# The lower parts of every second weight group move from GpSimd to VectorE in the second dense half

**Profiler page.** The page is one execution under the profiler, slowest core; times in us unless marked ns, Lnnn a source line. Parts: engine busy times, 40 slices in busy tenths (PEclk is TensorE's granted clock), DMA queues, the critical chain, the costliest instruction groups (busy, mean ns, idle before and its releaser), DMA issues.

```text
span 417.4 us, 6444 instructions
## 1 busy us (share of the span) xinstructions
PE 363.9 (87%) x1884; PEld 292.1 (70%) x1884; DVE 341.1 (82%) x720; ACT 274.3 (66%) x387; POOL 227.6 (55%) x251
## 2 busy tenths in 40 slices
PE   6766877999999999997989979678799899998982
PEld 5445755878888877873779979677588676766751
DVE  5998969898888999973869969665589988997985
ACT  3237844687778867682845636344579888898781
POOL 3679307788887877413981000000158888888840
PEclk9899999999999999996989989999999999999997
DMA  8800076999999886894558999999899899998852
GB/s 223 346 2 0 11 224 190 261 262 274 268 281 256 222 219 194 227 218 132 183 149 248 341 348 312 317 298 305 249 217 226 182 211 217 216 213 199 202 126 75
DMA packets 66673, 90.23 MB, mean 216 GB/s; under 512 B 8274, under 2 KB 47378, under 8 KB 66644
## 3 DMA queue, kind: packets, MB, share of 16 engines
q1 hardware_dynamic: 43396, 72.05, 63.9%
q0 software_dynamic: 4096, 8.40, 8.3%
q10 hardware_dynamic: 19152, 9.44, 7.7%
HBM read 74.52 MB, written 15.34 MB: 215 GB/s over the span
## 4 chain that ended last, share of the span: by engine, by line
PE 36%; POOL 17%; DVE 15%; DMA 12%; issue 8%; ACT 7%; SPq 4%; POOLq 0%; DVEq 0%; ACTq 0%
POOL arena L728 13%; PE ps L1571 13%; PE ps L1584 7%; PE ps L1717 6%; PE ps L1736 5%; PE ps L1593 4%; DVE ps L1123 4%; POOL w_lo L690 4%; DMA arena<-combine_scratch 4%; DVE g_lo L1129 3%; SPq L539 2%; DMA expert_rows<-work 2%; ACT arena L909 2%; DVE arena L1087 2%; ACT ps L848 2%
## 5 line engine op out<-in xcount | busy, mean ns | idle before, releaser
L728 POOL DMA_INDIRECT arena<-expert_rows,y_idx x64 | 63.2, 988 | 97.7 <-DMA expert_rows<-proj_sb 79.8
L848 ACT ACTIVATE ps<-ps 128x1024 f32<-128x1024 f32 x80 | 80.7, 1008 | 34.8 <-PE ps L1571 33.2
L1129 DVE TENSOR_TENSOR g_lo<-ps,g_hi 128x1024 fp32r<-128x1024 f32 x81 | 98.2, 1213 | 1.3 <-ACT g_hi L861 1.3
L861 ACT ACTIVATE g_hi<-ps 128x1024 fp32r<-128x1024 f32 x81 | 82.5, 1019 | 14.9 <-DVE ps L1123 14.9
L720 POOL DMA_INDIRECT dispatched<-xn,row_idx x64 | 62.1, 970 | 35.0 <-DVE row_idx L1186 18.0
L1123 DVE TENSOR_TENSOR ps<-ps,arena 128x1024 f32<-128x1024 f32 x44 | 54.2, 1231 | 17.2 <-ACT ps L848 11.5
L690 POOL TENSOR_TENSOR w_lo<-w_raw,w_hi 128x384 fp32r<-128x384 f32 x52 | 52.4, 1029 | 26.7 <-ACT w_hi L878 26.6
L1571 PE MATMUL ps<-h_hi,w_hi 128*128 128x512 f32 x162 | 53.5, 411 | 9.0 <-DVE g_lo L1129 7.2
L1593 PE MATMUL ps<-g_lo,w_hi 128*128 128x512 f32 x162 | 52.2, 404 | 3.8 <-DVE g_lo L1129 3.7
L1584 PE MATMUL ps<-g_hi,w_hi 128*128 128x512 f32 x162 | 51.5, 400 | 2.9 <-ACT g_hi L861 2.8
L1584 PE MATMUL ps<-g_hi,w_lo 128*128 128x512 f32 x162 | 51.1, 396 | 0.0
(11 more groups left out here) (223 smaller groups left out, 595.1 us busy)
## 6 DMA issues: line engine op xcount, KB each, us to landing
arena<-combine_scratch SPq DMA_DIRECT2D x88, 256.0 KB, 4.3
w_raw<-experts SPq DMA_DIRECT2D x35, 384.0 KB, 6.2
h2T<-combine_scratch SPq DMA_DIRECT2D x48, 256.0 KB, 4.7
xn<-combine_scratch SPq DMA_DIRECT2D x24, 256.0 KB
arena<-experts SPq DMA_DIRECT2D x36, 128.0 KB, 3.6
expert_rows<-work ACTq DMA_DIRECT2D x18, 256.0 KB, 4.7
h2T<-experts SPq DMA_DIRECT2D x20, 128.0 KB, 3.5
expert_rows<-wmod_sb ACTq DMA_DIRECT2D x9, 256.0 KB, 4.5
```

The costliest lines, as they stand in the source:

```text
L728: pool.indirect_dma_start(out=y_back(n, n + 1), out_offset=None, in_=y_rows[:, :], in_offset=bass.IndirectOffsetOnAxis(ap=y_idx[:, q, k:k ...
L848: act.activation(slot(z), slot(z), ACT.Silu).then_inc(silu_done, 1)
L861: act.activation(g_hi[:, k % RING, :].rearrange("p (b n) -> p b n", b=2), slot(z), ACT.Copy).then_inc(hi_ready, 1)
L1129: dve.tensor_tensor(g_lo[:, k % RING, :].rearrange("p (b n) -> p b n", b=2), slot(z), g_hi[:, k % RING, :].bitcast(F32).rearrange("p (b n) ...
```

**Timings so far.**

| what | value |
|---|---|
| time, median of 3 runs | 419.07 us (415.32 to 419.23) |
| the profiled execution | 419.39 us |
| its span | 417.4 us |
| busy in the span: TensorE matmul, VectorE, ScalarE, GpSimd | 87%, 82%, 66%, 55% |
| mean granted TensorE clock | 0.974 of full speed |

**Reference program.**

```
logits = x @ router_w.T + expert_bias
top_w, top_idx = top_k(sigmoid(logits), 8);  top_w = 2.5 * top_w / (sum(top_w) + 1e-9)
combine[t, e] = top_w where e is chosen, else 0
h1 = silu(einsum('th,eih->eti', x, w_gate))            # INTER = 64, HIDDEN = 128
routed = einsum('eti,ehi->th', h1 * combine.T[:, :, None], w_down)
shared = silu(x @ w_gate_shared.T) @ w_down_shared.T
out = x + gb * (routed + shared)
```

**Patch.** The lower parts of groups 18, 20, 22, 24 and 26 are made by VectorE in one subtraction of 128x768, placed after the last pair of the group that lies two before (p = 5, 11, 17, 23, 29) and ahead of that pair's `add_back`. GpSimd keeps groups 19, 21, 23 and 25 and, ahead of each, waits until the VectorE group before it is counted. VectorE's subtraction waits for the `w_hi` of its group and for the count of the groups before it.

```
+LO_BY_VECTOR = (18, 20, 22, 24, 26)
...
             def weights_lo(group):
+                if group in LO_BY_VECTOR:
+                    return
                 pool.wait_ge(w_hi_ready, group - HI_BY_ACT + 1)
+                if group - 1 in LO_BY_VECTOR:
+                    pool.wait_ge(w_split, group)
                 half = WG * P
...
+            def weights_lo(group):
+                dve.wait_ge(w_hi_ready, group - HI_BY_ACT + 1)
+                dve.wait_ge(w_split, group)
+                s, (raw, _) = group % RING, weights_at(group, True)
+                dve.tensor_tensor(w_lo[:, s, :], w_raw[:, raw, :], w_hi[:, s, :].bitcast(F32), ALU.subtract
+                                  ).then_inc(w_split, 1)
...
                     pair(i, k, i == TURNS - 1 and k == BODY - 1, True)
+                    if k % WG == WG - 1 and WG * i + k // WG + 2 in LO_BY_VECTOR:
+                        weights_lo(WG * i + k // WG + 2)
                     at = BODY * (i - DRAIN_TURN - 1) + k - BACK_FROM - 2
```

**Effect.** Change in run time: -1.1%.

The changed kernel takes 413.6 us in the median of 20 runs, the kernel before 416.29 in the median of 20; the ratio is 0.989 with a 95% interval of 0.9858 to 0.9921. By that ratio the change is 4.6 us (3.3 to 5.9) faster. The forecast was 415.2 against 419.07, a ratio of 0.9908. The profiled execution after took 413.51 us, its span 411.7.

The account below looks back on a forecast made before the run. GpSimd's fetches and subtractions were taken to bound the second half. Gains of 2.4 from inner(11) on, 1.03 at p = 7 and 0.5 at the end, less 0.06, made 3.9 us: 415.2 on the median's scale, range 411 to 418.8.

Parts of the forecast that it names:

- What bounds the kernel: Second half: GpSimd's visits, 9.66 us per group against TensorE's 8.37, make ScalarE wait 9.7 us for fetched rows.
- GpSimd's relief and the price of the moved subtraction: Second half: GpSimd's two-visit period falls from 19.31 to 17.4 us; each subtraction on VectorE adds 0.87.
- The predicted starts: GpSimd's four remaining subtractions, at p = 7, 13, 19, 25, would start at about 319.7, 337.4, 355 and 373 us.
- The bursts: After p = 11, 17, 23, 29, moved subtraction plus add_back on VectorE cost TensorE 0.80 us each, 3.2 in all.
- The formula B - 0.81: B us of other VectorE work between a gated_lo and the next gate costs TensorE B - 0.81, or nothing.
- 0.87 alone, put at 0.06: After p = 5, a moved subtraction with no add_back following, 0.87 us on VectorE, costs TensorE 0.06.
- Do the fetches keep up: yes: Second half: GpSimd's 17.4 us per six pairs stays under the new pace of 18.1, median landing 4.7 us.
- The second rival: Fetches stay the bound: ScalarE still waits for rows in pairs needing a visit's last fetch; 418.1 us, chance 0.15.
- Collisions: GpSimd's remaining subtractions block add_back: at p = 7 cost 1.04 instead of 2.07; at p = 13, 19, 25, 0.3 each.
- `finish_sparse`: After p = 21, its two steps on VectorE, 2.06 us, lose their cover and cost TensorE 1.25.
- The end: ScalarE's wait of 0.94 us before the last silu falls away; 0.5 counted as gain.
- The transfers: Transfers as the limit: given no chance apart from the second rival, as TensorE keeps its pitch at DMA share 0.96.

Follow-up runs that it names:

- e1: Changed kernel with VectorE's five moved subtractions cut to 8 of 768 columns, waits and GpSimd's work kept; ratio 0.9862 to the kernel before.
- e2: Against the changed kernel: GpSimd makes all nine lower parts again, VectorE repeats the same five into an unused tile; ratio 0.9984 to the kernel before.
- e9: Changed kernel with only half the columns of the second half's combine loads; one traced run, inner(3) to inner(35) 94.85 us.
- e11: As e7, with only half of the combine columns loaded; one traced run, inner(3) to inner(35) 92.49 us.
- e5: Changed kernel with eight fetches instead of six in GpSimd's visit 1, so two fetches ahead; ratio 0.9865 to the kernel before.
- e10: Changed kernel, two fetches ahead, VectorE's moved subtractions cut to 8 columns, half the combine columns loaded; one traced run, inner(3) to inner(35) 92.70 us.
- e4: Changed kernel with VectorE taking groups 19, 21, 23, 25 and GpSimd the other five; ratio 0.9883 to the kernel before.
- e7: Changed kernel with VectorE taking groups 19, 21, 23, 25 and GpSimd two fetches ahead; ratio 0.9846 to the kernel before.
- e8: Changed kernel with all nine lower parts made by VectorE, GpSimd left with only fetches; ratio 0.9893 to the kernel before.
- e12: Changed kernel with GpSimd's remaining subtractions in one instruction of 768 columns instead of two halves; inner(3) to inner(35) 94.97 us.

**Why the prediction came out right, point by point.**

- **What bounds the kernel: right.** Both halves of it were tried: taking GpSimd's work away gives the gain (e1, with hardly any work added to VectorE, has it too), adding VectorE's without that gives nothing (e2).
- **GpSimd's relief and the price of the moved subtraction: right.** The pitch is 0.87, as worked out. From one subtraction of GpSimd to the next it is 17.8, 17.7 and 18.9 us, the last two with waits for `w_hi` of 0.33 and 0.87; without these 17.8, 17.4 and 18.1, where 17.4 was forecast (bounds 17.2 and 18.0). The predicted starts, 319.7, 337.4, 355 and 373, are all late by about the 1.2 us by which the second half began earlier, but for the last.
- **The bursts: right in kind, too small in size.** The term was 0.80 each; e9, in which nothing else is there, shows 1.02, 1.01, 0.61 and 0.95, 3.6 in all instead of 3.2. The formula B - 0.81 gave 0.66. Its 0.81 is 0.52 of idle time and 0.29 by which `g_lo` is ahead of TensorE. The rows of `inner(14)`, `(20)` and `(32)` wait 0.17 for `g_lo`, so before these bursts the 0.29 was already used up; with the 0.52 alone the cost is 1.49 - 0.52 = 0.97, measured 0.95 to 1.02. The row of `inner(26)` has no such wait, and there the whole formula holds: 1.49 - 0.81 = 0.68, measured 0.61. So also in e11, where 0.87 alone, put at 0.06, cost 0.34 to 0.42 behind rows that wait 0.17: 0.87 - 0.52 = 0.35. That ScalarE's `w_hi` one pair earlier uses up the 0.29, as the prediction feared, is likely but was not tried by itself. And saving the bursts by themselves would not win these microseconds: in e1 the losses at `inner(15)` and `(21)` stay.
- **"Do the fetches keep up: yes" is the step that failed.** It compared pitches, 18.1 against 17.4. But GpSimd's visit now starts from `w_hi` of p = 3v + 1, and the quartet that ends with its fourth fetch is wanted at p = 3v + 5, four pairs or 11.2 us later. From the rows: subtraction at 318.51, fourth fetch at 324.87 lasting 1.40, its rows there at 330.33; 11.8 us. A loop that takes longer than the pairs it is given stalls whatever the mean pitch; 3.1 us of waits stayed. (The second rival, too, looked for them behind the last fetch of a visit, not behind the fourth.) It cost little, because the bursts stood in the same pairs: the extra is about 0.5 us, at `inner(33)` (1.46 against e9's 0.95). This is luck, not foresight.
- **Collisions: the sum too large, with errors of both signs.** Forecast 1.04 at p = 7 and 0.3 at each of the other three, 1.94; measured 0.09 at `inner(11)`, 1.02 at `inner(17)`, 0.05 and 0.01 at `inner(23)` and `(29)`, 1.17. At p = 7 the assumption failed that the `add_back` stands through both halves; at p = 13 it did stand (2.08 us), and there was no room made already. The gain at p = 7 was luck: the `add_back` began 0.63 us after GpSimd's subtraction where it had begun 0.36 ahead of it, and nothing in the prediction told that the order would turn.
- **`finish_sparse`: right**, 1.25 forecast, 1.29 measured, and 1.29 to 1.30 in e1, e2, e5 and e10, 1.28 in e9. In e4, e7, e8 and e11, where a moved subtraction stands after p = 20, the pair before, it is 1.46.
- **The end:** 0.83 gained after `inner(35)` instead of 0.5; ScalarE's wait for rows there is gone, as forecast, but no run separates it from the rest of the end.
- **The transfers, given nothing apart from the second rival:** right only in so far as the changed kernel has no wait for a combine load. They are part of the 11.8 us loop above: in e9, with half of the combine loads, a fetch lands after 3.1 us instead of 4.8 at the median and all 3.1 us of waits for rows are gone, though the stretch is only 0.5 us shorter, as the bursts remain. And they are what comes next. With the fetches ahead, e7 waits 5.2 us for combine loads, and cutting these by half takes the stretch from 95.61 to 92.49.

The sum: a gain of 3.66 in the stretch and 0.83 behind it is 4.5 in the profiles, against 3.9 forecast and 4.6 (3.3 to 5.9) by the ratio of the runs. That these agree is in part luck. From `inner(11)` on the loss was forecast to go from 7.75 to 5.35, a gain of 2.4, and went to 6.03 (395.42 - 322.43 - 66.96), a gain of 1.72; up to `inner(11)` a gain of 0.97 was forecast and 1.94 came. The second made up for the first. No variant that computes everything is clearly faster than the change: e5 (0.9865) and e7 (0.9846) have intervals that overlap its own.

**What to carry to other kernels.**

Check a relief against the loops that it leaves, not only against mean pitches: find the wait that starts the relieved engine's work, add up to the point where its result is wanted, and compare with the pairs in between. Two causes in the same pair hide one another, so a removal that gains nothing doesn't show that the removed thing was free; remove both, and see that each alone brings the loss back. When several engines are within a few per cent of one another, as TensorE, VectorE, GpSimd and the transfers here, look for the next bound close behind the one removed.

**What the runs showed of the hardware that I had not expected.**

Whether a VectorE instruction with two SBUF inputs gets in between two GpSimd subtractions issued back to back depends on when it begins. In the changed kernel, e1, e9 and e10, `add_back`s that began 0.55 to 0.87 us after the first half of 128x384 came through (0.63 us after, at 319.14 against 318.51: 0.94 us long; 0.55 after in e1, at 333.92 against 333.37: 1.04); those that began 0.46 us or less after it, or ahead of it, were held until both halves were done (0.46 after, at 336.74 against 336.28: 2.08; 0.42 after in e1, at 370.28 against 369.86: 2.13; 0.33 ahead in e10, at 333.34 against 333.67: 2.89). The 2.91 us of the earlier trace rows, too, belong to an `add_back` that by its record began 0.36 us ahead of GpSimd's subtraction (320.35 against 320.71) and was yet held, over two instructions; so they bear out that the two engines exclude each other, not that the one whose record starts first goes first. Whether GpSimd takes the interface before its recorded start, or VectorE's record starts before it asks, no run shows. One subtraction of 768 columns took 1.85 us, two of 384 took 1.99.

The Trainium skill, page SBUF — State Buffer, section Who interferes with whom, says that the instruction that issues first holds the shared interface for its whole length. e12 agrees within one instruction (the `add_back` ends 0.54 us after GpSimd's); across two instructions in a row it may or may not change hands, as above.

The fetches show a second regularity, in the kernel before and after. One that begins while an `add_back` or a moved subtraction runs ends 0.80 to 0.84 us after the end of that instruction: the fetch at 314.02 takes 1.30 us, the subtraction it meets ends at 314.50; that at 324.87, the fourth of the loop above, takes 1.40, the `add_back` from 324.78 ends at 325.46; that at 333.91 of the earlier trace rows takes 1.42, with an end at 334.51. One that had begun earlier is not lengthened: the fetch at 330.32 in the changed kernel takes 0.95, with a subtraction from 330.73 on.
